# A second bank for the last two units' planes, and a new written order of all engines, in the second block of a two-block network

## The diff under test

The odd planes of the last two units (6 and 7) write their gate and up products into bank 0, which is the convolution's bank otherwise, instead of bank 6; their `up` then waits for the readers of the plane before the last one only. The lists of all engines are written in another order, and the weights' pieces stand at other places in them: `FIRST` goes from -2 to -9 so that a call such as `weights_hi(p + 9, 0)` falls ahead of all others. Nothing is computed differently.

```diff
-    FIRST, LAST = -2, BATCH + 2
+    FIRST, LAST = -9, BATCH + 2
...
-        G, U = ps[:, 6, 0:UTOK], ps[:, 6, UTOK:2 * UTOK]
+        LAST_UNITS = UNITS - UT
+
+        def up_bank(u, j):
+
+            bank = 0 if u >= LAST_UNITS and j % 2 else 6
+            return ps[:, bank, 0:UTOK], ps[:, bank, UTOK:2 * UTOK]
+
+        def bank_readers(u, j):
+
+            return hf_v.at(u, j - 1 if u >= LAST_UNITS and (u > LAST_UNITS or j > 0) else j)
...
-            for q in range(PIECES):
-                weights_lo(0, q)
             for p in range(FIRST, LAST):
...
-                norm(p - 1, 0)
+                spread(p, 0, 0)
                 decayed_state(p - 1, 2)
                 rms(p - 1, 1)
-                spread(p, 0, 0)
+                spread(p, 0, 1)
                 unit_norm(p - 2, 0)
-                spread(p, 0, 1)
                 norm(p - 1, 1)
                 skipped(p - 1, 3)
+                weights_lo(p + 6, 1)
+                weights_lo(p, 3)
+                values(p - 1, 3)
+                weights_lo(p + 6, 2)
+                values(p, 0)
...
+                weights_lo(p + 8, 0)
...
-                act.activation(hs[:, j % 2, :], G, ACT.Silu).then_inc(hs_act.sem, 1)
+                act.activation(hs[:, j % 2, :], up_bank(u, j)[0], ACT.Silu).then_inc(hs_act.sem, 1)
...
-                conv_silu(p + 1, 4)
-                gate(p, 0, 0)
-                unit_out(p - 1, 0)
                 hidden_hi(p - 1, 1, 7)
                 split_x(p + 2, 0)
+                by_features_hi(p, 2)
+                gate(p, 0, 0)
+                weights_hi(p + 2, 1)
+                conv_silu(p + 1, 4)
+                split_x(p + 2, 1)
+                squares(p, 2)
                 conv_silu(p + 1, 5)
-                tile_x(p + 1, 0)
+                unit_out(p - 1, 0)
                 hidden_hi(p, 0, 0)
+                weights_hi(p + 2, 2)
...
-                weights_hi(p + 2, 0)
...
-                weights_hi(p + 2, 1)
...
-                weights_hi(p + 2, 2)
...
-                weights_hi(p + 2, 3)
...
+                weights_hi(p + 9, 0)
...
+                weights_hi(p + 2, 3)
...
-                dve.tensor_tensor(hf[:, j % 2, :], U, hs[:, j % 2, :], ALU.mult).then_inc(hf_v.sem, 1)
+                dve.tensor_tensor(hf[:, j % 2, :], up_bank(u, j)[1], hs[:, j % 2, :], ALU.mult).then_inc(hf_v.sem, 1)
...
-                pe.wait_ge(hf_v.sem, hf_v.at(u, j))
+                pe.wait_ge(hf_v.sem, bank_readers(u, j))
+                if u >= LAST_UNITS and j % 2:
+                    pe.wait_ge(decay_act.sem, decay_act.at(BATCH - 1, 1))
                 pe.wait_ge(mlp_lo, ((j + 1) * GU - 1) // PIECE + 1)
-                for i, bank in enumerate((G, U)):
+                for i, bank in enumerate(up_bank(u, j)):
...
             for p in range(FIRST, LAST):
-                unit_x(p - 1, 1)
                 down(p - 1, 0, 5)
-                tile_seg(p, 2, 0)
+                tile_seg(p, 2, 1)
+                down(p - 1, 0, 6)
+                up(p - 1, 1, 0)
                 projected(p, 0)
-                up(p - 1, 1, 0)
-                tile_seg(p, 2, 1)
+                up(p - 1, 1, 1)
...
                 within_tile(p + 1, 1)
+                unit_x(p, 1)
+                tile_bc(p + 1, 2)
```

More of the change, by code:

```diff
@@ L1569, in weights_lo @@
                                    ALU.subtract).then_inc(mlp_lo, 1)
-            for q in range(PIECES):
-                weights_lo(0, q)
             for p in range(FIRST, LAST):
[L1574 to L1577, removed]
-                norm(p - 1, 0)
+                spread(p, 0, 0)
                 decayed_state(p - 1, 2)
                 rms(p - 1, 1)
-                spread(p, 0, 0)
+                spread(p, 0, 1)
                 unit_norm(p - 2, 0)
-                spread(p, 0, 1)
                 norm(p - 1, 1)
                 skipped(p - 1, 3)
+                weights_lo(p + 6, 1)
[3 more added lines that the diff above has]
+                values(p, 0)
+                spread(p, 1, 0)
                 spread(p, 1, 1)
-                values(p, 0)
+                rms(p - 1, 2)
                 decayed_values(p, 0)
[L1589 to L1592, removed]
+                weights_lo(p + 8, 0)
                 skipped(p, 0)
                 rms(p - 1, 3)
-                decayed_state(p, 1)
[L1596 to L1601, removed]
+                values(p, 1)
+                skipped(p, 1)
+                unit_norm(p - 2, 1)
+                spread(p, 2, 1)
+                spread(p, 2, 0)
+                norm(p - 1, 2)
+                skipped(p, 2)
+                decayed_values(p, 1)
+                norm(p - 1, 3)
+                values(p, 2)
+                decayed_state(p, 1)
+                rms(p, 0)
+                spread(p, 3, 0)
+                spread(p, 3, 1)
                 decayed_values(p, 2)
-                unit_norm(p - 2, 1)
-                rms(p, 0)
+                norm(p, 0)
         @block.scalar
@@ L1747, in _ @@
             for p in range(FIRST, LAST):
+                gate(p - 1, 1, 6)
+                hidden_hi(p - 1, 1, 5)
+                conv_silu(p + 1, 3)
+                normalized(p, 0)
+                tile_decay(p, 3, 1)
+                gate(p - 1, 1, 7)
                 conv_last_tap(p + 1, 5)
                 hidden_hi(p - 1, 1, 6)
-                gate(p - 1, 1, 7)
                 normalized(p, 1)
-                tile_decay(p + 1, 0, 0)
                 unit_x_hi(p, 0)
                 decays(p + 1)
-                by_features_hi(p, 2)
-                conv_silu(p + 1, 4)
-                gate(p, 0, 0)
-                unit_out(p - 1, 0)
+                tile_x(p + 1, 0)
+                tile_decay(p + 1, 0, 0)
                 hidden_hi(p - 1, 1, 7)
                 split_x(p + 2, 0)
+                by_features_hi(p, 2)
[4 more added lines that the diff above has]
+                squares(p, 2)
                 conv_silu(p + 1, 5)
-                tile_x(p + 1, 0)
+                unit_out(p - 1, 0)
                 hidden_hi(p, 0, 0)
+                weights_hi(p + 2, 2)
+                tile_gate(p, 3)
                 gate(p, 0, 1)
+                tile_decay(p + 1, 0, 1)
                 tile_b(p + 1, 0)
[L1766 to L1769, removed]
-                weights_hi(p + 2, 0)
                 gate(p, 0, 2)
                 tile_x(p + 1, 1)
-                tile_decay(p + 1, 0, 1)
-                gate(p, 0, 3)
-                tile_b(p + 1, 1)
+                hidden_hi(p, 0, 1)
+                squares(p, 3)
                 steps_out(p + 2)
-                weights_hi(p + 2, 1)
-                squares(p, 3)
                 hidden_hi(p, 0, 2)
                 by_features_hi(p, 3)
+                gate(p, 0, 3)
+                tile_decay(p + 1, 1, 0)
                 softplus(p + 2)
-                weights_hi(p + 2, 2)
-                tile_decay(p + 1, 1, 0)
+                tile_b(p + 1, 1)
                 conv_last_tap(p + 2, 0)
-                weights_hi(p + 2, 3)
-                tile_x(p + 1, 2)
                 gate(p, 0, 4)
+                unit_out(p - 1, 1)
                 hidden_hi(p, 0, 3)
@@ L1792, in _ @@
                 gate(p, 0, 5)
-                tile_x(p + 1, 3)
[L1794 to L1801, removed]
-                tile_b(p + 1, 2)
[L1803 to L1810, removed]
+                hidden_hi(p, 0, 4)
+                tile_x(p + 1, 2)
+                gate(p, 0, 6)
+                squares(p + 1, 0)
+                hidden_hi(p, 0, 5)
+                normalized(p, 2)
+                conv_silu(p + 2, 0)
+                by_features_hi(p + 1, 0)
+                tile_gate(p + 1, 1)
+                normalized(p, 3)
@@ L1811, in _ @@
+                gate(p, 0, 7)
+                hidden_hi(p, 0, 6)
+                conv_last_tap(p + 2, 2)
+                tile_decay(p + 1, 2, 0)
+                unit_x_hi(p, 1)
+                hidden_hi(p, 0, 7)
+                tile_x(p + 1, 3)
+                tile_b(p + 1, 2)
                 gate(p, 1, 0)
-                unit_out(p - 1, 1)
-                tile_decay(p + 1, 2, 1)
-                conv_last_tap(p + 2, 3)
                 hidden_hi(p, 1, 0)
                 gate(p, 1, 1)
-                conv_silu(p + 2, 2)
@@ L1818, in _ @@
-                tile_gate(p + 1, 2)
-                by_features_hi(p + 1, 1)
+                tile_decay(p + 1, 2, 1)
+                conv_silu(p + 2, 1)
+                conv_last_tap(p + 2, 3)
+                weights_hi(p + 9, 0)
                 gate(p, 1, 2)
                 hidden_hi(p, 1, 1)
-                tile_decay(p + 1, 3, 0)
                 hidden_hi(p, 1, 2)
                 gate(p, 1, 3)
+                tile_decay(p + 1, 3, 0)
+                gate(p, 1, 4)
+                tile_gate(p + 1, 2)
@@ L1825, in _ @@
+                hidden_hi(p, 1, 3)
+                weights_hi(p + 2, 3)
+                by_features_hi(p + 1, 1)
+                hidden_hi(p, 1, 4)
```

(178 more changed lines are left out.)

## The program it belongs to

```python
def _L1_attn_ref(x, in_proj_w, conv_w, conv_b, A_log, D, dt_bias, norm_w, out_proj_w):
    ...
        proj = x @ in_proj_w.T
        ...
        xBC = jax.nn.silu(conv).transpose(0, 2, 1)        # causal, 4 taps, by channel
        ...
        dt = jax.nn.softplus(dt_raw + dt_bias)
        A = -jnp.exp(A_log)
        ...
        Y = _ssd_scan(X, A_disc, B_heads, C_heads, BLOCK_LEN)[:, :L]
        Y = Y + x_heads * D[None, None, :, None]
        y = Y.reshape(Bsz, L, D_INNER)
        y = y * jax.nn.silu(z)
        rms = jnp.sqrt(jnp.mean(y * y, axis=-1, keepdims=True) + 1e-05)
        y = y / rms * norm_w
        return y @ out_proj_w.T

def _L1_ffn_ref(x, w_gate, w_up, w_down):
    ...
    gate = jnp.einsum('bsd,hd->bsh', x, w_gate)
    up = jnp.einsum('bsd,hd->bsh', x, w_up)
    gated = jax.nn.silu(gate) * up
    return jnp.einsum('bsh,dh->bsd', gated, w_down)

x = _layernorm(x + _L1_attn_ref(x, ...), axis=-1)
x = _layernorm(x + _L1_ffn_ref(x, ...), axis=-1)
```

## The kernel as it stood

| | before |
|---|---|
| median of 3 runs (lowest to highest) | 718.6 us (718.38 to 719.78) |
| the profiled execution: its time, its span | 720.3 us, 718.5 us |
| TensorE (PE) busy | 626.6 us, 87% |
| VectorE (DVE) busy | 490.8 us, 68% |
| ScalarE (ACT) busy | 449.8 us, 63% |
| GpSimd (POOL) busy | 346.8 us, 48% |
| mean granted TensorE clock, share of full speed | 0.951 |

### One profiled run, no edit

How to read it: one execution, slowest core, us unless ns; L and a number is a source line. 1 busy time by engine, 2 the same in 40 slices (tenths; PEclk the granted TensorE clock), 3 DMA queues, 4 the chain that set the end, 5 groups by cost and what they waited for, 6 DMA issues and landing times.

```text
span 718.5 us, 13103 instructions
## 1 busy us (share of the span) xinstructions
PE 626.6 (87%) x4328; PEld 561.5 (78%) x4328; DVE 490.8 (68%) x1074; ACT 449.8 (63%) x839; POOL 346.8 (48%) x387
## 2 busy tenths in 40 slices
PE   2677898999899999989247999999999999999984
PEld 1465787999798989988125688889988899989973
DVE  2378778776767776756366897676779777757642
ACT  2577476467636454555356986967787878785432
POOL 1377564635554645425193875543455546552111
PEclk9989899999999999999576999999999999999998
DMA  7500200110010010144000000000000000000000
GB/s 253 204 31 0 89 1 16 45 48 13 2 60 36 26 60 2 61 165 174 0 0 1 1 0 3 0 2 1 14 4 1 16 1 16 2 16 1 16 16 30
DMA packets 14786, 25.62 MB, mean 36 GB/s; under 512 B 6368, under 2 KB 11776, under 8 KB 13440
## 3 DMA queue, kind: packets, MB, share of 16 engines
q1 hardware_dynamic: 14720, 24.78, 9.8%
HBM read 22.62 MB, written 2.16 MB: 34 GB/s over the span
## 4 chain that ended last, share of the span: by engine, by line
PE 37%; DVE 7%; ACT 3%; issue 3%; POOL 0%; DMA 0%; ACTq 0%; POOLq 0%; DVEq 0%
PE ssd_ps L73 7%; PE ssd_ps L75 7%; PE ssd_ps L74 7%; PE ssd_ps L2324 6%; PE ssd_ps L2251 3%; DVE ssd_cv L1879 3%; PE ssd_ps L2262 1%; PE ssd_ps L2239 1%; PE ssd_ps L2230 1%; PE ssd_ps L2270 1%; PE ssd_ps L2196 1%; PE ssd_ps L2231 1%; PE ssd_ps L2146 1%; DVE ssd_m L1901 1%; PE ssd_ps L2220 0%
## 5 line engine op out<-in xcount | busy, mean ns | idle before, releaser
L383 POOL TENSOR_TENSOR moe_hf<-moe_hf,moe_spread 128x256 f32<-128x256 f32 x64 | 62.9, 986 | 99.2 <-DVE moe_hf L942 79.6
L73 PE MATMUL gla_ps<-x_hi,w_moe_hi 128*128 128x256 f32 x320 | 93.2, 291 | 3.6 <-issue 2.5
L75 PE MATMUL gla_ps<-x_hi,w_moe_lo 128*128 128x256 f32 x320 | 89.7, 280 | 0.0
L74 PE MATMUL gla_ps<-x_lo,w_moe_hi 128*128 128x256 f32 x320 | 89.4, 279 | 0.0
L605 ACT ACTIVATE moe_hs<-gla_ps 128x256 f32<-128x256 f32 x80 | 30.7, 384 | 79.7 <-PE gla_ps L75 79.4
L73 PE MATMUL ssd_ps<-mlp_x_hi,w_mlp_hi 128*128 128x256 f32 x256 | 74.0, 289 | 4.0 <-issue 3.2
L75 PE MATMUL ssd_ps<-mlp_x_hi,w_mlp_lo 128*128 128x256 f32 x256 | 71.7, 280 | 0.0
L74 PE MATMUL ssd_ps<-mlp_x_lo,w_mlp_hi 128*128 128x256 f32 x256 | 71.5, 279 | 0.0
L73 PEld LDWEIGHTS gla_ps<-x_hi,w_moe_hi 128*128 128x128 f32 x320 | 60.5, 189 | 8.1 <-issue 4.8
L942 DVE TENSOR_TENSOR moe_hf<-gla_ps,moe_hs 128x256 f32<-128x256 f32 x80 | 33.9, 423 | 40.1 <-ACT moe_hs L605 37.7
L74 PEld LDWEIGHTS gla_ps<-x_lo,w_moe_hi 128*128 128x128 f32 x320 | 60.4, 189 | 0.6
(11 more groups left out here) (292 smaller groups left out, 2142.1 us busy)
## 6 DMA issues: line engine op xcount, KB each, us to landing
moe_spread<-kept SPq DMA_DIRECT2D x8, 1024.0 KB, 4.7
w_moe_raw<-in_w_moe SPq DMA_DIRECT2D x4, 960.0 KB, 12.1
w_mlp_raw<-in_w_mlp SPq DMA_DIRECT2D x1, 3072.0 KB, 11.5
gla_xT<-in_xT SPq DMA_DIRECT2D x4, 512.0 KB, 3.9
x_tokens<-in_x SPq DMA_DIRECT2D x1, 2048.0 KB, 10.2
out_x<-mlp_acc SPq DMA_DIRECT2D x8, 256.0 KB, 2.1
w_ssd_raw<-in_w_ssd SPq DMA_DIRECT2D x1, 1288.0 KB, 6.2
w_ssd_out_raw<-in_w_ssd_out SPq DMA_DIRECT2D x1, 512.0 KB, 7.1
```

Source lines behind the costliest of these rows:

```text
L73: pe.matmul(out, a[0], b[0], start=start, stop=False)
L74: pe.matmul(out, a[0], b[1], start=False, stop=False)
L75: return pe.matmul(out, a[1], b[0], start=False, stop=stop)
L383: pool.tensor_tensor(hf[:, j % 2, :], hf[:, j % 2, :], spread[:, :, j - SHARED], ALU.mult).then_inc(hw_p.sem, 1)
```

## A guess before measuring

In the second block, waits were taken to bound two stretches and TensorE's own work the long middle. Sum: 718.6 - 7 - 5 + 1, given as 707 us; 700.0 to 714.0 in 8 of 10.

## Timing with the edit

Run time went down by 0.59%.

| | before | after |
|---|---|---|
| median of 5 runs (lowest to highest) | 719.4 us (718.38 to 719.78) | 714.89 us (713.78 to 715.8) |
| the profiled execution: its time, its span | 720.3 us, 718.5 us | 715.8 us, 714.1 us |
| VectorE (DVE) busy, 1074 instructions in both | 490.8 us | 499.2 us |

The ratio is 0.9941, with a 95% interval from 0.9925 to 0.9957: the change makes the kernel 0.6% faster, 4.5 us by the medians, where 707.0 us was forecast. The profiled execution is the longest of the five. VectorE's busy time rose by 8.4 us with the same instructions.

The account below looks back on a forecast made before the run.

Parts of the forecast that it names:

- The start: Start of the second block: with GpSimd's weight pieces 0 to 2 early, the taps start near 367 instead of 374, about 7 us saved.
- The middle: Long middle of the second block: work unchanged, TensorE busy 40.00 of 40 us, so a new order gains nothing; counted 0.
- the way to the other side: Steady passes: the new order fits worse, four passes each lose 4 us or more on TensorE, ending at 723 us; slower 0.07.
- The bank: Last two units: two banks take 0.3 to 0.45 us less per plane, 3 us in the last unit, 2 in the one before.
- The store: Kernel's end: last but one unit's output stands behind ScalarE's last hidden part, the last sum waits for its store; about 1 us lost.

## Afterwards

### Why the forecast got the parts right and the sum wrong

**Main cause.** Runs are compared by their ratios to the kernel before, timed beside them. The whole change took the kernel from 719.4 to 714.89 us (ratio 0.9941), where 707.0 was forecast. Its two local parts, the weights' early pieces and the second bank, gain about 11 us when put into the old lists (708.41 us, ratio 0.9843). The new written order takes 7.0 us of it back. Most of that has one place: in three passes VectorE's `hidden` of a unit's first plane stands behind the gating of a tile (its output times `silu(z)`). Beside GpSimd's spread, which lays a tile's step sizes out for its decay masks, that gating takes 2.18 us instead of 0.68, and TensorE waits 1.57 us. With that one call moved ahead of the gating the kernel took 709.46 us (ratio 0.9852), 6.4 us less than the whole change by the ratios; in the traces 5.3 us of it come back at these three places. With the order kept and GpSimd's spread of one tile in four cut to an eighth it took 706.75 us (0.9840).

**The start was right in kind and slightly too large.** The forecast had about 7 us from GpSimd's pieces no longer running beside VectorE's step sizes. The two operations fell from 3.36 and 3.34 us to 0.19 each. With the pieces alone put back the kernel took 721.8 us, 5.8 us more than the whole change by the ratios and a constant 6.6 to 6.7 us in the trace from 410 us on. That all later work inherits this lead, which the forecast assumed, is what the constant distance shows.

**The middle is the step that failed.** The forecast said that the work there is unchanged, that TensorE is busy 40.00 of 40 us, that a new order can only open stalls or close small ones, and counted 0. It named the stalls as the way to the other side, but did not look for one. They came: the lead that the start gave was 5.9 us at the second sequence's transposes, and the last but one unit began 0.15 us later than in the kernel before. And they could be looked for beforehand: the forecast had just read at the start that a VectorE operation beside GpSimd stretches to several times its length. It did not ask which operations the new lists would put beside GpSimd's spreads, nor what stands behind them. The gating's 16 operations took 13.6 us before and 22.8 after, 9.2 us more; VectorE's busy time as a whole rose by 8.4, although three operations of the start had become 7.8 us shorter.

The Trainium skill, page "SBUF — State Buffer", section "SBUF: two separate sides", gives the rule: VectorE and GpSimd share a pair of ports that is "an exclusive lock, not a bandwidth split", held for a whole instruction, and a VectorE operation with two SBUF inputs needs it against a GpSimd operation that reads SBUF. The traces agree: the gating ended half a microsecond after GpSimd's spread did, and with the old lists, where it began after the spread's end, it took 0.68 us.

**The bank was right in kind and too small in size.** The forecast had 0.3 to 0.45 us per plane, 3 us in the last unit and 2 in the one before, 5 together. In the last unit the distance from silu to silu fell from 2.6 us to 2.1, and to 1.4 at the first and the last step, 0.7 per step on the mean. With one bank put back alone the kernel took 722.42 us, 6.7 us more by the ratios, in the trace 4.9 us in the last unit and 2.3 in the one before. The forecast took less than the 0.56 us it had read between the starts of the last down matmul and the next up. Nearly all of it went: that distance is now 0.11 us, as between any two matmuls there.

**The store was right in kind and somewhat too small.** The forecast gave back about 1 us because the output of the unit before the last stands behind the last hidden part on ScalarE and the last sum waits for its store. That sum now starts 1.73 us after TensorE's end instead of 0.43, 1.3 us more. With that output alone moved ahead of the last silu, the last sum came 1.8 us earlier relative to the rest, and the kernel took 712.84 us (ratio 0.9914; only the trace separates it from the whole change).

**The sum.** The forecast's own terms, 718.6 - 7 - 5 + 1, make 707.6 and not 707; that changes nothing here. By the ratios: 5.8 us from the pieces and 6.7 from the bank, less 7.0 for the order, make 5.5; measured are 4.2 (0.0059 of 719.4). Each ratio has an interval of 0.0013 to 0.0028 to either side, one to two microseconds, so the parts add up as well as they can be known. In the first pass the new order is about 2 us behind the old one as well. There too TensorE waits, 0.92 us, for VectorE's sum of states, which stands behind two operations that take 1.92 and 1.99 us beside GpSimd's spread, and that wait is gone with the short spread; which of the order's moves put them there was not tried. The store's cost is also part of the order's 7.0 us, and against it the new order makes the last unit 1.8 us shorter than the old lists with the bank do.

### What to carry to other kernels

When the written order of several engines changes, the sum of work says nothing of the middle: for each operation that a bottleneck engine waits for, look at what now stands ahead of it on its own engine, and what runs on a neighbour engine at that time. A VectorE operation with both inputs in SBUF should not be planned by its length alone, but beside GpSimd's list; put the operation that others wait for ahead of it, or let it follow GpSimd's. And a change in many parts is best read by undoing each part alone: here two parts were worth 6 us each, and the third hid more than half of that.

### What the runs showed that had not been expected

How sharply the place of the inputs decides. These are all of VectorE's operations that write the tile's output in the second block of the kernel after, all 128x512 in size (view of one tile: count, then shortest, median and longest in ns):

```profile
L1951 DVE TENSOR_TENSOR ssd_y<-ssd_y,ssd_gz x16: 678/1543/2182, 400.1 to 667.4; 128x512 f32<-128x512 f32 x16
L1923 DVE TENSOR_TENSOR ssd_y<-ssd_ps,ssd_decay x12: 675/680/683, 405.9 to 664.8; 128x512 f32<-128x512 f32 x12
L1931 DVE TENSOR_TENSOR ssd_y<-ssd_y,ssd_xk x12: 678/686/2370, 407.1 to 665.5; 128x512 f32<-128x512 f32 x12
L1939 DVE TENSOR_TENSOR ssd_y<-ssd_ps,ssd_y x12: 676/686/692, 409.9 to 666.5; 128x512 f32<-128x512 f32 x12
L1944 DVE TENSOR_TENSOR ssd_y<-ssd_ps,ssd_xk x4: 681/690/694, 399.3 to 614.1; 128x512 f32<-128x512 f32 x4
```

The three lines with an input in PSUM (`ssd_ps`) never took more than 694 ns. The two lines with both inputs in SBUF took 678 ns at best and up to 2370. This is not because the former ran at quieter times: by the two engines' timelines, 14 of their 28 operations ran for over nine tenths of their time beside a GpSimd operation. The longest of a line against its shortest points to contention which the busy time counts as work.

The granted clock differs between runs in the half-idle start, and may move later marks a little. From 345 to 360 us TensorE was busy 3.2 to 3.6 of 15 us in each of three profiles (before, the change, the hidden moved), with the clock granted at 0.50, the lower level of 1.2 GHz. From 360 to 370 us its mean was 0.93 before, 0.52 in the profile of the change and 0.70 with the hidden moved, so that the change's convolution began with matmuls at the lower level. In the profile with the hidden moved, the first sequence's transposes came 0.3 us earlier than in the change's and the second sequence's 1.2 us, though no call before them differs between the two. Marks of two profiles should be compared as differences from a common point.
